# Both parts of two weight chunks made on GpSimd, with every engine's list of work set anew

### What is the reference?

```python
xn = (x - mean(x)) / sqrt(var(x) + 1e-5)          # x: 4 x 1024 x 128
k, q, v = xn @ W_K, xn @ W_Q, xn @ W_V            # 16 heads of 64, projections of 128
scores = causal(k . q) / sqrt(64)
s = W_O @ concat_heads(softmax(scores) @ v)       # back to 4 x 1024 x 128
g = silu(relu(xn @ W1 + b1) @ W2 + b2)            # 128 -> 512 -> 128
out = x + s * g
```

### What does the change do?

ScalarE made `w_hi` of chunks 2 and 3 (the third and the fourth) and VectorE their `w_lo`. Now GpSimd makes both parts of both, behind its split of chunk 1 and ahead of its first sum. `WH.r` is the new entry; it copies the whole chunk once its load has landed. Every list is set anew: on ScalarE the copy of the first half of x (X.0) comes ahead of the second half's standard deviation (DV.1), and K.0.0 ahead of WS.0; on TensorE one D moves from before X.1 to behind KH (the first two matmuls of K.0.0), and two W1 projections stand ahead of B.0.0 where there was one, and six K and Q projections with three V stand in one row ahead of B.6.0. The same entries are worked as before. Some of the lists' lines:

```diff
     "pe": [
-        "D.0 X.0 D.1 D.2 D.3 D.4 X.1 KH K.0.0 Q.0 W1.1 B.0.0 B.0.1 W1.3 K.1.1 K.0.1 W1.0 V.0.2 B.0.2 B.0.3 K.2.0 W1.2",
...
+        "D.0 X.0 D.1 D.2 D.3 X.1 KH D.4 K.0.0 Q.0 W1.2 W1.0 B.0.0 B.0.1 K.0.1 W1.1 K.1.0 K.1.1 Q.2 W1.3 V.0.4 B.0.2",
+        "B.0.3 K.2.1 V.0.2 V.0.3 B.0.4 B.0.5 Q.1 V.0.1 W2 V.0.0 B.1.0 S.0.0 S.0.1 B.1.1 S.0.2 B.1.2 S.0.3 B.1.3 S.0.4",
...
+        "B.5.5 V.1.7 Q.7 K.7.0 V.1.5 K.6.0 K.7.1 Q.6 V.1.3 K.6.1 V.1.4 B.6.0 B.6.1 PV.3.0 PV.3.1 B.6.2 S.5.0 S.5.1",
...
     "act": [
-        "DV.0 NN.0 DV.1 X.0 NN.1 W1S X.1 WS.0 K.0.0 Q.0 W1.1 WS.1 W1.3 K.1.1 K.0.1 W1.0 V.0.2 WS.2 K.2.0 W1.2 V.0.0",
-        "EX K.1.0 K.2.1 Q.1 Q.2 T.0 W2 S.0.0 S.0.1 V.0.5 V.0.6 S.0.2 S.0.3 S.0.4 K.3.0 V.0.7 V.0.4 WS.3 S.0.5 K.3.1",
...
+        "DV.0 NN.0 X.0 DV.1 NN.1 W1S X.1 K.0.0 WS.0 Q.0 W1.2 W1.0 WS.1 K.0.1 W1.1 K.1.0 K.1.1 Q.2 W1.3 V.0.4 K.2.1",
+        "V.0.2 V.0.3 EX V.0.1 Q.1 T.0 W2 V.0.0 S.0.0 S.0.1 S.0.2 S.0.3 S.0.4 S.0.5 K.3.0 K.2.0 K.3.1 V.0.6 Q.3 V.0.5",
...
     "dve": [
-        "MO.0 MO.1 VA.0 NA.0 NB.0 MO.2 MO.3 VA.1 NA.1 NB.1 X.0 X.1 K.0.0 Q.0 B.0.0 B.0.1 K.1.1 W1S K.0.1 B.0.2 B.0.3",
-        "K.2.0 B.0.4 B.0.5 K.2.1 T.0 K.1.0 Q.2 Q.1 B.1.0 WS.2 B.1.1 B.1.2 M.0.0 B.1.3 M.0.1 M.0.2 K.3.0 M.0.3 B.1.4",
...
-        "B.3.2 M.1.4 B.3.3 B.3.4 M.1.5 M.2.0 WS.3 B.3.5 M.2.1 M.2.2 M.2.3 K.4.0 M.2.4 Q.5 Q.4 RR.0 K.5.0 K.4.1 T.3",
...
+        "MO.0 MO.1 VA.0 NA.0 NB.0 MO.2 MO.3 VA.1 NA.1 NB.1 X.0 X.1 K.0.0 Q.0 B.0.0 B.0.1 K.0.1 K.1.0 K.1.1 Q.2 W1S",
+        "B.0.2 B.0.3 K.2.1 B.0.4 B.0.5 T.0 Q.1 B.1.0 B.1.1 B.1.2 M.0.0 B.1.3 M.0.1 B.1.4 B.1.5 M.0.2 K.3.0 M.0.3 T.1",
...
     "pool": [
-        "NP.0 FH FL NP.1 W1S WS.0 WS.1 A.0.1 A.0.2 A.0.3 A.0.4 A.0.5 A.1.1 A.1.2 A.1.3 A.1.4 A.1.5 A.2.1 A.2.2 A.2.3",
...
+        "NP.0 FH FL NP.1 W1S WS.0 WS.1 WH.2 WS.2 WH.3 WS.3 A.0.1 A.0.2 A.0.3 A.0.4 A.0.5 A.1.1 A.1.2 A.1.3 A.1.4",
...
@@ -450,6 +450,9 @@
                     t = (2 * e[1] + 2) * EACH - 1
                     nc.gpsimd.tensor_scalar(x_nat[:, t, :], x_nat[:, t, :], rstd[:, t:t + 1], shift[:, t:t + 1],
                                             ALU.mult, ALU.add).then_inc(xn_pool, 1)
+                if e[0] == "WH":
+                    pool.wait_ge(w_in[e[1]], 16)
+                    nc.gpsimd.tensor_copy(w_hi[:, e[1]], w_raw[:, e[1]]).then_inc(w_hi_done[e[1]], 1)
                 if e[0] == "WS":
                     split_w(e[1])
                 if e[0] == "A":
@@ -820,11 +823,6 @@
 
         @block.vector
         def _(dve):
-            def split_w(r):
-                dve.wait_ge(w_hi_done[r], 1)
-                nc.vector.tensor_tensor(w_lo[:, r], w_raw[:, r], w_hi[:, r].bitcast(F32), ALU.subtract)\
-                    .then_inc(w_lo_done[r], 1)
-
             nc.vector.memset(warm[:, :], 0.0).then_inc(warm_ready, 1)
 
             def moments(n):
@@ -875,8 +873,6 @@
                     dve.wait_ge(mask_in, 16)
                     nc.vector.tensor_scalar(b2_neg[:, 0:1], b2_sb[:, 0:1], -1.0, None, ALU.mult).then_inc(b2_done, 1)
                     nc.vector.tensor_copy(seen_ps[:, 0:STEP], mul_mask).then_inc(seen_ready, 1)
-                if e[0] == "WS":
-                    split_w(e[1])
                 if e[0] in ("K", "Q"):
                     p = e[1]
                     bank = bank_of(e)
```

More of the change, by code:

```diff
@@ L46 @@
     "pe": [
[12 rows of a table removed]
[12 rows of a table added]
     ],
     "act": [
[7 rows of a table removed]
[7 rows of a table added]
     ],
     "dve": [
[9 rows of a table removed]
[9 rows of a table added]
     ],
     "pool": [
[3 rows of a table removed]
[3 rows of a table added]
     ],
     "sp": [
-        "RA.0 RB.0 RA.1 RC.0 RB.1 RA.2 RC.1 RA.3 RB.2 RB.3 RC.2 RA.4 RC.3 RB.4 RC.4 RA.5 RA.6 RB.5 RC.5 RB.6 RC.6",
+        "RA.0 RB.0 RA.1 RC.0 RA.2 RB.1 RB.2 RC.1 RA.3 RB.3 RC.2 RA.4 RC.3 RB.4 RA.5 RC.4 RB.5 RA.6 RB.6 RC.5 RC.6",
     ],
```

### What did one profiled run look like?

One profiled execution on the slowest core, in us unless ns is written; L12 is line 12 of the kernel. 1 busy time (PEld: TensorE's weight loads), 2 busy tenths in 40 slices (PEclk: granted clock), 3 DMA queues, 4 the chain that ended last, 5 costly groups with the idle time before them and its releaser, 6 DMA issues.

```text
span 149.5 us, 3190 instructions; the slowest of 8 cores (148.8 to 149.5 us)
## 1 busy us (share of the span) xinstructions
PE 143.3 (96%) x1146; PEld 99.2 (66%) x1146; DVE 107.1 (72%) x285; ACT 98.9 (66%) x187; POOL 89.1 (60%) x89
## 2 busy tenths in 40 slices
PE   6799999999999999999999999999999999999990
PEld 4566665587756866774777886676847865688450
DVE  1869897658996786899789668977465822059983
ACT  3287899988786786688659886679877786250000
POOL 7465100004919099699638469996599999895220
PEclk9999999999999999999999999999999999999998
DMA  4898000000000000000002000200004020002102
GB/s 132 227 305 262 31 7 0 2 0 0 0 4 0 0 4 0 1 0 5 2 2 71 4 0 1 71 4 0 4 7 126 15 75 0 0 8 71 70 2 70
DMA packets 5371, 5.93 MB, mean 40 GB/s; under 512 B 2412, under 2 KB 3436, under 8 KB 5356
## 3 DMA queue, kind: packets, MB, share of 16 engines
q1 hardware_dynamic: 5068, 5.47, 12.5%
q10 hardware_dynamic: 288, 0.26, 0.5%
HBM read 5.41 MB, written 0.29 MB: 38 GB/s over the span
## 4 chain that ended last, share of the span: by engine, by line
PE 92%; DVE 3%; DMA 2%; issue 1%; ACT 0%; DVEq 0%
PE pair L633 25%; PE z_ps L649 21%; PE pair L608 10%; PE pair L494 5%; PE pair L509 4%; PE pair L499 4%; PE pair L671 4%; PE pair L574 3%; PE pair L575 2%; PE pair L576 2%; PE pair L659 2%; PE pair L595 2%; DMA tokens<-x 2%; PE z_ps L515 1%; PE pair L649 1%; PE pair L538 1%
## 5 line engine op out<-in xcount | busy, mean ns | idle before, releaser
L472 POOL TENSOR_TENSOR acc<-acc,prob 128x768 f32<-128x768 f32 (+5 forms) x44 | 52.1, 1183 | 12.7 <-DVE prob L936 8.3
L788 ACT ACTIVATE prob<-pair 128x896 f32<-128x896 f32 (+4 forms) x48 | 37.0, 812 | 13.6 <-PE pair L633 13.0
L649 PE MATMUL z_ps<-prob,vals 128*64 128x384 f32 (+7 forms) x248 | 34.1, 408 | 0.0
L649 PEld LDWEIGHTS z_ps<-prob,vals 128*64 128x64 f32 x248 | 15.6, 136 | 13.2 <-issue 10.0
L911 DVE CUSTOM_DVE_ANT_0 pair<-pair,consts_sb,part_max 128x256 f32<-128x256 f32 (+1 forms) x32 | 18.5, 623 | 7.0 <-PE pair L608 6.6
L911 DVE CUSTOM_DVE_ANT_0 pair<-pair,consts_sb 128x256 f32<-128x256 f32 (+1 forms) x32 | 17.1, 583 | 8.1 <-PE pair L608 7.9
L936 DVE SCALAR_TENSOR_TENSOR prob<-prob,seen_ps 128x128 f32<-128x128 f32 (+1 forms) x56 | 14.8, 294 | 11.3 <-ACT prob L788 11.3
L918 DVE TENSOR_REDUCE part_max<-pair 128x2 f32<-128x1024 f32 x16 | 19.1, 1221 | 4.1 <-PE pair L608 4.0
L709 ACT ACTIVATE less_max<-turned 4x128 fp32r<-4x128 f32 x64 | 19.7, 307 | 3.4 <-DVE turned L980 2.5
L633 PE MATMUL pair<-q_hi,k_lo 64*128 64x448 f32 (+7 forms) x128 | 20.7, 311 | 0.0
L465 POOL COPY acc<-prob 128x128 f32<-128x128 f32 x8 | 2.3, 291 | 30.7 <-DVE prob L936 30.5
(11 more groups left out here) (102 smaller groups left out, 230.9 us busy)
## 6 DMA issues: line engine op xcount, KB each, us to landing
tokens<-recip_rows SPq DMA_DIRECT2D x14, 128.0 KB, 3.2
early<-wqkv SPq DMA_DIRECT2D x3, 384.0 KB, 9.4
wo_sb<-wo SPq DMA_DIRECT2D x1, 512.0 KB, 8.5
tokens<-x ACTq DMA_DIRECT2D x2, 128.0 KB, 3.4
tokens<-x SPq DMA_DIRECT2D x2, 128.0 KB, 3.2
early<-w SPq DMA_DIRECT2D x1, 256.0 KB, 4.3
early<-wqkv SPq DMA_DIRECT2D x1, 256.0 KB, 5.4
w_sb<-w SPq DMA_DIRECT2D x1, 256.0 KB, 8.3
```

What stands on the lines that cost most here:

```text
L472: nc.gpsimd.tensor_tensor(a[:, :, q0:OWN], a[:, :, q0:OWN], prob[:, slot % RING, :, col:col + queries_of(j)], ALU.add)\
L649: last = mm(bank[lo_half(h), to:to + q1 - q0], vals[:, HOME[p // 2], j, (p % 2) * P + h * DH:(p % 2) * P + (h + 1) * DH], prob[:, (p * NS ...
L788: nc.scalar.activation(prob[:, slot % RING, :, 0:width], pair_of(e)[:, :, 0:width], ACT.Exp)\
```

### How long did it take before?

| | |
|---|---|
| median of three runs, slowest core | 151.26 us |
| the profiled execution: its own time / its span | 151.34 us / 149.5 us |
| PE (TensorE matmul) busy | 143.3 us, 96% of the span |
| DVE (VectorE) busy | 107.1 us, 72% |
| ACT (ScalarE) busy | 98.9 us, 66% |
| POOL (GpSimd) busy | 89.1 us, 60% |
| busy from 15 to 30 us: ACT / DVE, by stretches of 5 us | 88 to 95% / 70 to 88% |
| the chain of waits that ended last | PE 92%, DVE 3%, DMA 2%, issue 1% |
| granted TensorE clock, mean of a core | 0.995 to 1.000 |

### What was predicted before the run?

TensorE was taken to bound the kernel, with only gaps to win back: 151.26 us less 0.8 us (0.5, 0.1 and 0.2 us; GpSimd's work free) gave about 150.5 us, with 149.2 to 152.2 us to hold it 8 times in 10.

### Did it help?

Run time stayed within half a per cent, up by 0.34%.

| | before | after |
|---|---|---|
| median, slowest core | 151.25 us | 151.70 us |
| range of the seven runs each, one disturbed run of before left out | 150.97 to 151.27 | 151.54 to 151.77 |
| ratio, 95% interval | | 1.0034 (1.0022 to 1.0047) |
| profiled execution's own time / span | 151.34 / 149.5 us | 151.54 / 149.7 us |
| spans of the eight cores in the profile | 148.8 to 149.5 us | 148.6 to 149.7 us |

The page of the kernel after, on its slowest core (core 3): the busy times, the chain that ended last, and the waits of that core (us in total, times, longest us).

What follows compares the result with a forecast made beforehand.

Steps and rivals of the forecast that it cites:

- three terms: Gains on TensorE: 0.5 us between 15 and 30 us, 0.1 us at the start, 0.2 us in later gaps.
- TensorE bounds the kernel and its work stays: Whole kernel: TensorE is busy for 96% of the span, no matmul goes away, so only gaps can be won back.
- GpSimd's new work costs nothing: GpSimd, 15.6 to near 22 us: 6.1 us of added work fits in its 20.1 us wait for the first masked slot.
- Relief of ScalarE and VectorE with the new order worth 0.5 us between 15 and 30 us: 15 to 30 us: TensorE restarts after short waits for these two busy engines; relief and order together win 0.5 us.
- 0.1 us from the head: Start: first high part copied about 0.8 us earlier, low part still behind VectorE's normalisation, so 0.1 us gained.
- 0.2 us from later gaps: After 30 us: TensorE's gaps are few; reordering may win 0.2 us, and the tail stays.
- The strongest way to the other side: PSUM pairs changing hands elsewhere, or GpSimd slowing VectorE at 16 to 22 us: waits of 0.3 to 0.8 us, making 152.5 us.

### Why was the prediction wrong?

Forecast were 150.5 us, faster by 0.8 us; measured were 151.70 us, slower by 0.45 us (ratio 1.0034, 1.0022 to 1.0047). The time lay inside the range of 149.2 to 152.2 us, but on the other side of the kernel before. The step that failed is the worth of the new order: the sum put it down as gains alone, 0.8 us in three terms, of which none was found, and the one new wait that reaches TensorE had no term.

**The main cause of the loss: one entry of VectorE's list, a reciprocal that waits for a DMA, stands too early.** The reciprocal of pair 4's softmax sums (RR.4) came to stand ahead of two score blocks' row maxima (B.7.3 and B.7.4) instead of behind them. VectorE waits 1.74 to 2.97 us there on every core; it waited 0 us before. Some 2.4 us of this are free: for 1.8 us the scores it would work on aren't there yet, and TensorE has other work for 0.6 us more. On the core where the transfer is latest, 2.97 us, TensorE loses 0.62 us (15.24 against 14.62 us for one stretch), and that core is the slowest of the eight. With the entry alone moved back in the new kernel no core loses anything in that stretch (14.61 or 14.62 us on all eight; 151.52 us against 151.48 of the kernel before). With the entry left and its transfer issued nearly 2 us sooner neither (151.38 us). And with the entry alone put early in the old kernel, five cores of eight lose 0.2 to 1.1 us in the same stretch and the kernel takes 151.97 us against 151.48.

**TensorE bounds the kernel and its work stays: right.** From its first projection to its last list entry it takes 136.0 us in both kernels, save on one or two cores of eight. Busy time hides the rest: TensorE shows as busy for 11.82 of 12.00 us (107 to 119 us) in the stretch in which core 3 lost 0.62 us. The Trainium skill, "Perfetto Trace Analysis", says in its opening lines that busy time of matmuls is a bad metric because matmuls are pipelined; this trace agrees, with those 0.18 us of shown idle time against 0.62 us lost.

**GpSimd's new work costs nothing: right.** It was to take 6.1 us, from 15.6 us to near 22 us. It took 5.5 us (copies of 0.83 us each where 1.2 us was the estimate, subtractions of 1.85 us), until 21.4 us on core 3, and GpSimd then still waits 13.4 us for the first masked slot. The move alone, in the old kernel, gave 151.50 us against 151.48.

**Relief of ScalarE and VectorE with the new order worth 0.5 us between 15 and 30 us: wrong.** The engines were 70 to 95% busy there, and that was taken for a cause of gaps on TensorE. No row had shown such gaps: in the old trace TensorE is busy for 14.98 of these 15.00 us, and the chain that ended last runs there through TensorE's own instructions but for 0.02 us. The relief alone left TensorE's time from the first projection on at 135.95 to 136.06 us, against 136.0. With the new order too, and the one entry put back, it was 136.03 to 136.12 us. A busy neighbour was no proof that TensorE was waiting for it.

**0.1 us from the head and 0.2 us from later gaps: wrong, both zero.** The first high part of x was copied up to 0.79 us earlier, as forecast (3.17 instead of 3.96 us after VectorE's first statistics of x). But TensorE's list has the turning of the second half (X.1) ahead of the first projection in both kernels, and that projection starts 5.32 us after these statistics at the earliest in both. In the core's own time it starts at 8.75 to 9.48 us in the old kernel and at 8.55 to 9.43 us in the new one, mostly as x lands. The later gaps are in the 136.0 us.

**The strongest way to the other side was seen only in kind.** The forecast named, as what could make the kernel slower, PSUM pairs that change hands in other places, and GpSimd slowing VectorE. GpSimd slowed nothing that TensorE needs: with the chunks alone moved in the old kernel its 136.0 us stayed. A PSUM pair was what TensorE waited for in the end, but because VectorE stood at a transfer. The reciprocals' new places, which were in the diff, were not held against the times at which their transfers land. In the old trace core 3 issues this transfer at 112.2 us. With the 1.96 to 2.91 us from issue to reciprocal that the new kernel shows, it would land at 114.2 to 115.1 us, and VectorE starts B.7.3 at 114.17 us there: for the new place the transfer was just in time at best.

**What stays open.** The loss was 0.45 us on one chip and 0.22 us on another. Of it 0.23 us (151.75 against 151.52) goes away when the entry moves back, though these two medians are of different chips and the timed intervals of the variants (about 0.3% wide on either side) don't separate them; it is the traces that do. Whether the entry is all of the first 0.45 us isn't settled. Nor is why the transfer lands up to 1.1 us later behind two larger ones than alone, and why most on one core. With the transfer issued sooner the new kernel took 151.38 us against 151.48; whether that is a gain (ratio 0.9963 to 1.0031) isn't shown either.

### What carries over to other kernels?

An instruction that waits for a DMA belongs in an engine's list behind the work that can be done meanwhile, with slack for the latest core and not the median one: here a median wait of 2.2 us was free, and 2.97 us made one core in eight the slowest. When lists are set anew, go through every entry with an outside wait and hold its new place against the time at which that transfer lands, its turn in the issuing queue and the transfers ahead of it included. A wait's length doesn't tell its price: VectorE waits 4.4 to 5.3 us in front of the next reciprocal, pair 5's, on every core, and TensorE loses nothing. Relief of an engine brought nothing here, where TensorE's own waits did not name it.

### What was not expected of the hardware?

- **The price of a wait is not linear, and partly luck.** With the reciprocal two entries earlier still the kernel took 157.75 us. On the mildest core VectorE waited 2.5 us and TensorE lost 1.9 us (16.54 against 14.62 us for the stretch); on the hardest it waited 4.49 us and TensorE lost 6.8 us (21.37), for it then worked at half clock from 116 to about 123 us. Two cores whose TensorE stood idle alike (2.72 and 2.71 us) lost 2.99 us at full clock and 4.58 us with a stretch at half clock. The Trainium skill, "TensorE: Matmul & The Clock Gate", section "HAM oscillation — how this bites in real kernels", describes this: a wait for a DMA throttles TensorE, and the work behind it starts cold. This run agrees on the core with 0.51 of the clock after 3.66 us of standing still, though TensorE's wait was for VectorE there, which waited for the DMA.
- **Issuing a transfer varies by a factor of three.** Each pair's reciprocals are spread by two transfers (RC). The second of them took 0.57 to 0.60 us of SyncE's queue for the other pairs of the new kernel, but for pair 2 it took 1.19 to 1.48 us, and 1.28 to 1.82 us with the reciprocal moved back. A later transfer in the same list leaves that much later.
- **A small transfer lands later behind large ones.** The 4 KB of pair 4's sums, issued right behind two transfers of 128 KB, took 1.96 to 2.91 us from issue to reciprocal; issued ahead of them, at most 1.89 us.
- **The casts on GpSimd were cheap.** 0.83 us for 128x768, as on ScalarE (0.84 us), where scaling from the 0.40 us of 128x256 gave 1.2 us.
